# A scatter table moved from GpSimd to VectorE, a store moved to ScalarE, and stacked operands padded from 24 to 128 rows

**Trace summary.** How to read it: one execution, slowest core, us unless ns; L and a number is a source line. 1 busy time by engine, 2 the same in 40 slices (tenths; PEclk the granted TensorE clock), 3 DMA queues, 4 the chain that set the end, 5 groups by cost and what they waited for, 6 DMA issues and landing times. The chain is left out here.

```text
span 993.1 us, 19090 instructions
## 1 busy us (share of the span) xinstructions
PE 898.3 (90%) x7675; PEld 769.1 (77%) x7675; DVE 563.6 (57%) x1064; ACT 551.4 (56%) x948; POOL 88.7 (9%) x102
## 2 busy tenths in 40 slices
PE   4945689999999999999999999999999999955895
PEld 3524479898889898989888888889898989844564
DVE  2795455656564656555656565655556565624563
ACT  2512166767566656666666666665657575741331
POOL 0021000000000000000000000000000000184670
PEclk8975799999999999999999999999999999996955
DMA  6019557575656566766676667666665664532141
GB/s 176 7 40 251 150 126 172 123 172 134 157 137 154 148 144 155 152 160 139 160 151 159 139 163 151 160 140 160 144 167 127 170 117 94 113 87 63 48 124 35
DMA packets 70263, 133.32 MB, mean 134 GB/s; under 512 B 24097, under 2 KB 53449, under 8 KB 70089
## 3 DMA queue, kind: packets, MB, share of 16 engines
q1 hardware_dynamic: 66784, 124.53, 52.8%
q0 software_dynamic: 2048, 7.34, 2.7%
q10 hardware_dynamic: 1344, 0.23, 0.2%
HBM read 52.59 MB, written 5.57 MB: 59 GB/s over the span
## 5 line engine op out<-in xcount | busy, mean ns | idle before, releaser
L1264 ACT ACTIVATE probsT<-ps_T 125x448 f32<-125x448 f32 x384 | 195.2, 544 | 176.7 <-PE ps_T L1138 176.6
L1365 DVE CUSTOM_DVE_ANT_0 scores<-ps_scores,mask_sb 112x1500 f32<-112x1500 f32 x128 | 219.7, 1717 | 80.1 <-PE ps_scores L1127 72.9
L1138 PEld LDWEIGHTS ps_T<-ident,scores 112*125 112x125 f32 x1536 | 200.2, 188 | 16.9 <-ACT probsT L1264 2.7
L1138 PE MATMUL ps_T<-ident,scores 112*125 112x112 f32 x1536 | 207.6, 271 | 1.5 <-ACT probsT L1264 1.2
L1254 ACT ACTIVATE scores<-scores,shift 112x1500 f32<-112x1500 f32 x128 | 197.1, 1540 | 0.0
L1115 PE MATMUL ps_proj<-wkvT,room 128*125 128x256 f32 x1152 | 159.4, 289 | 6.3 <-DVE v_sb L1343 6.3
L1107 PE MATMUL ps_proj<-room,wkvT 128*128 128x500 f32 x576 | 158.6, 412 | 5.4 <-DVE room L1348 3.3
L1152 PE MATMUL ps_out<-probsT,v_sb 125*32 125x112 f32 x3072 | 159.6, 260 | 0.0
L1115 PEld LDWEIGHTS ps_proj<-wkvT,room 128*125 128x125 f32 x1152 | 146.5, 189 | 15.1 <-DVE v_sb L1343 6.5
L1152 PEld LDWEIGHTS ps_out<-probsT,v_sb 125*32 125x32 f32 x3072 | 144.2, 110 | 15.5 <-issue 10.6
L1352 DVE SCALAR_TENSOR_TENSOR room<-ps_proj,xbk,room 128x500 fp32r<-128x500 f32 x96 | 70.8, 738 | 125.2 <-ACT room L1249 125.2
(11 more groups left out here) (251 smaller groups left out, 587.5 us busy)
## 6 DMA issues: line engine op xcount, KB each, us to landing
k_stack<-room SPq DMA_DIRECT2D x384, 187.5 KB, 4.0
ctx_rows<-in_ctx SPq DMA_DIRECT2D x48, 500.0 KB
mask_sb<-in_mask_BxSxS_ff SPq DMA_DIRECT2D x32, 328.1 KB
q_stack<-q_hi SPq DMA_DIRECT2D x32, 112.0 KB, 5.4
q_hi<-k_stack SPq DMA_DIRECT2D x4, 448.0 KB, 3.8
q_lo<-k_stack SPq DMA_DIRECT2D x4, 448.0 KB, 4.0
q_stack<-q_lo SPq DMA_DIRECT2D x16, 112.0 KB, 5.5
x_sb<-in_x SPq DMA_DIRECT2D x1, 896.0 KB, 6.5
```

The costliest lines, as they stand in the source:

```text
L1138: last = nc.tensor.transpose(ps_T[0:LT, (TB * t + k) % 2, j * PN:(j + 1) * PN], scores[:, t % 2, (k * TC + j) * LT:(k * TC + j + 1) * LT], ...
L1264: nc.scalar.activation(probsT[:, t % 2, k * TC:(k + 1) * TC], ps_T[0:LT, (TB * t + k) % 2, 0:TC * PN].rearrange("p (j n) -> p j n", j=TC), ...
L1365: nc.vector.tensor_tensor_reduce(out=split(scores[:, t % 2], NC), in0=ps_scores[0:PN, :, 0:LC], in1=split(mask_sb[:, a], NC), scale=-1.0, ...
```

**Old kernel.**

| what | before |
|---|---|
| time, median of 3 (lowest to highest) | 991.91 us (989.51 to 992.74) |
| profiled execution, time / span | 994.79 us / 993.1 us |
| TensorE matmul busy, whole span | 898.3 us (90%) |
| VectorE, ScalarE, GpSimd busy | 563.6, 551.4, 88.7 us |
| mean granted TensorE clock | 0.934 |

**Reference program.**

```python
# x: (16, 56, 256); D = H = 256, NS = 2048, E = 8 experts, top 2
x = layernorm(x + attn(x))
x = layernorm(x + xattn(x, ctx))          # 16 batches, the last one matters here
xt = x.reshape(-1, H)                     # 896 tokens
logits = clip(xt @ gate_w.T, -50, 50)
top_w, top_idx = top_k(logits, 2)
rw = softmax(top_w)
weighted = (softmax(expert_atom_weights) @ atoms) * sigmoid(importance)   # (E, NS)
vals = einsum('tk,tks->ts', rw, weighted[top_idx])
xg = xt[:, mask_idx % H]                                     # gather
contrib = segment_sum((xg * vals).T, mask_idx // H, H)       # scatter
out = layernorm(x + xt @ W.T + contrib.T)
```

**Change tried.** The table is written by VectorE between the score operations of the last batch, two tiles a step. Both transposes of half 0 stand in the first slot of that batch, and ScalarE issues the stores of the transposed tokens behind its own copies (for both halves). On GpSimd the wait for the stacked keys moves behind the first three gathers. `w_stack` and the two share stacks have 128 rows and are cleared by GpSimd, so that rows 24 to 127 are zero; the copies into them wait for the clearing. From tile 25 (`POOL_FROM`) of the 32 on, the low part is formed by GpSimd, after the gathers of half 1, and no longer by VectorE.

```diff
+                nc.gpsimd.memset(keep["w_stack"][:].bitcast(F32), 0.0).then_inc(const_set, 1)
+                pool.wait_ge(const_set, 5)
...
-UNITS_LAST = [([("T", 0, 0)], [("T", 1, 0)], []), ([("L", 0, 0)], [("L", 1, 0)], []), ([], [], [("C", 0, 0)]), ([], [], [])]
+UNITS_LAST = [([("T", 0, 0), ("T", 1, 0)], [], []), ([("L", 0, 0)], [("L", 1, 0)], []), ([], [], [("C", 0, 0)]), ([], [], [])]
...
-        "c_stack": take("room", HALF, rows=EST * E),
+        "c_stack": take("room", HALF),
...
-def rows_on_gpsimd(nc, pool, keep):
-
-    e, steps = expert_room(keep), keep["row_steps"]
-    pool.wait_ge(steps, 2)
-    pool.wait_ge(keep["channels"], 2)
-    for j in range(NST):
-        nc.gpsimd.tensor_scalar(e["pick_r"][:, j], e["channel_row"], e["row_f"][:, j:j + 1], None, ALU.is_equal).then_inc(steps, 1)
+def table_on_vector(nc, dve, keep, j):
+
+    e = expert_room(keep)
+    if j == 0:
+        dve.wait_ge(keep["channels"], 2)
+        dve.wait_ge(keep["row_steps"], 2)
+    nc.vector.tensor_scalar(e["pick_r"][:, j], e["channel_row"], e["row_f"][:, j:j + 1], None, ALU.is_equal).then_inc(keep["row_steps"], 1)
...
+        nc.scalar.wait_ge(keep["stack_cleared"], h + 1)
         nc.scalar.activation(shares_stack(keep, h)[0:E], bank[0:E, 0:HALF], ACT.Copy).then_inc(keep["c_hi_ready"], 1)
...
-                store_transposed(sp, io, keep, 0)
...
-                for p in range(NP):
-                    pool.wait_ge(k_in[p], 16 * STACK * B)
-                rows_on_gpsimd(nc, pool, keep)
+                nc.gpsimd.memset(shares_stack(keep, 0).bitcast(F32), 0.0).then_inc(keep["stack_cleared"], 1)
                 pool.wait_ge(keep["x2T_stored"][0], 16)
                 for j in range(NST):
+                    if j == XG_EARLY:
+                        for p in range(NP):
+                            pool.wait_ge(k_in[p], 16 * STACK * B)
...
+                            if u == ("T", KT - 1, 0):
+                                store_transposed(act, io, keep, 0)
...
                     if t == 0:
                         rows_on_vector(nc, dve, keep)
+                        dve.wait_ge(unit_in_psum, units_before(last, 1))
+                    for j in range(NST * t // NP, NST * (t + 1) // NP):
+                        table_on_vector(nc, dve, keep, j)
...
-        "w_stack": sb("w_stack", [EST * E, NS], F32R),
+        "w_stack": sb("w_stack", [P, NS], F32R),
...
+POOL_FROM = NST + 9
...
-        keep["c_stack1"] = sb("c_stack1", [EST * E, HALF], F32R)
+        keep["c_stack1"] = sb("c_stack1", [P, HALF], F32R)
...
-            return n < NST
+            return n < NST or n >= POOL_FROM
...
-                store_transposed(sp, io, keep, 1)
...
+                nc.gpsimd.memset(keep["c_stack1"][:].bitcast(F32), 0.0).then_inc(keep["stack_cleared"], 1)
...
                 for j in range(NST):
                     pool.wait_ge(prod_ready, j + 1)
                     gather_on_gpsimd(nc, pool, io, keep, 1, j)
+                for n in range(NST, len(UNIT)):
+                    low(n)
...
+                    if u == ("T", KT - 1, 0):
+                        store_transposed(act, io, keep, 1)
```

More of the change, by code:

```diff
@@ L623, in expert_room @@
     }
-XG_ROOM = 9
+XG_ROOM, XG_EARLY = 9, 3
 def half_of(h):
@@ L647, in load_indices, with store_transposed @@
                  allow_slow_non_contiguous=True).then_inc(keep["idx_col_in"], 16)
-def store_transposed(sp, io, keep, h):
-    sp.wait_ge(keep["x2T_full"], KT * (h + 1))
-    sp.dma_start(io["x2T"][h].rearrange("(m p) t -> p m t", p=P), expert_room(keep)["x2T"][:, KT * h:KT * (h + 1)]).then_inc(keep["x2T_stored"][h], 16)
+def store_transposed(act, io, keep, h):
+    act.wait_ge(keep["x2T_full"], KT * (h + 1))
+    act.dma_start(io["x2T"][h].rearrange("(m p) t -> p m t", p=P), expert_room(keep)["x2T"][:, KT * h:KT * (h + 1)]).then_inc(keep["x2T_stored"][h], 16)
 def gather_on_gpsimd(nc, pool, io, keep, h, j):
@@ L1558, in kept_later @@
         "col_ready": sem("col_ready"),
+        "stack_cleared": sem("stack_cleared"),
         "x2T_full": sem("x2T_full"),
@@ L1651, in _, with low @@
             def _(pool):
-                for n in range(NST):
+                nc.gpsimd.memset(keep["c_stack1"][:].bitcast(F32), 0.0).then_inc(keep["stack_cleared"], 1)
+                def low(n):
                     if on_pool(n):
@@ L1657, in _ @@
                         nc.gpsimd.tensor_tensor(prod_lo[:, n % BUFS], prod[:, n % BUFS], prod_hi[:, n % BUFS].bitcast(F32), ALU.subtract).then_inc(lo_pool, 1)
+                for n in range(NST):
+                    low(n)
                     if n == POW_AT:
```

**Effect.** New time over old: 0.9714, so faster.

The kernel with the change takes 962.45 us (median of 4, 959.29 to 964.11) against 990.71 us for the kernel before, run beside it: a ratio of 0.9714 (95% interval 0.9675 to 0.9753), some 28 us faster. The two profiled executions differ a little more, 993.1 us of span before and 962.3 us after.

What follows compares the result with a forecast made beforehand. The prediction took GpSimd's table and gathers to set the pace between last batch and feed-forward, and the lower clock to slow half 1: 992 - 15 + 1 - 2 - 9 = 967 us, range 957 to 979 us.

Steps and rivals of the forecast that it cites:

- The seam: Between last batch and feed-forward: table off GpSimd lets gathers end near 882 us, TensorE's idle time shrinks to about 4, 15 us gained.
- VectorE's table: In the last batch: sixteen 128x256 operations, some 0.4 us each, 6.5 us in gaps, about 1 us of that on the path.
- A higher clock at the start of the phase: At the feed-forward start, where the clock is at its lower level: a shorter idle time may save 2 us.
- The clock in half 1: After the wait for half 1's gathers: 128-row products likely bring the upper clock back some 6 us later, saving some 9 us.
- Seven low parts of half 1 on GpSimd: In half 1: handing seven low parts to GpSimd keeps VectorE off the path; no size of its own given.
- The strongest way to no gain: Clock falls in the short idle time, stays at 0.50 through half 0 too; with VectorE's table delaying scores, about 993 us.

**Why the prediction was right.**

The prediction named 967 us with 957 to 979 us, and 962.45 us was measured (ratio to the kernel before 0.9714, interval 0.9675 to 0.9753). The main cause of the gain is double: GpSimd no longer writes the scatter table, 14.4 us of work, ahead of its gathers, which (with three gathers moved ahead of a wait) cut TensorE's idle time between cross-attention and feed-forward from 19.4 to 2.9 us; and with the products padded to 128 rows the clock comes back while the second half of the tokens (half 1) is worked on, which shrank that half from 38.5 to 25.1 us. The two pieces add up: the kernel before with nothing but the padding was 13.3 us faster (976.86 against 990.16 us), and the changed kernel with 24 rows put back was still 16.3 us faster than before (973.91 us), 29.6 us together against 28.3 us measured for the whole change.

**The seam, 15 us forecast: right, 16.5 us measured.** The step was that GpSimd's 14.4 us of table, and then its sixteen gathers, hold the block open. The thirteen gathers behind the keys were to end near 882 us and ended at 882.95 us. With the table put back on GpSimd behind the wait for the keys, and everything else of the change kept, the idle time was 20.8 us and the kernel took 978.08 us. The store of the transposed tokens, issued earlier by ScalarE, mattered less: with it alone put back on SyncE the kernel took 966.96 us, and the last gather and TensorE's start both came 3.5 us later. So the gathers still time the start, even now. In all six traces TensorE begins 3.4 to 3.6 us after the last gather is issued (900.11 to 903.66 us before, 882.95 to 886.33 us after), while its idle time varies from 1.2 to 20.8 us.

**VectorE's table, 1 us on the path forecast: right, 1.2 us.** The sixteen operations took 5.2 us in all, against 14.4 us on GpSimd, and most fell into gaps. The last 45 us of the batch, counted from one and the same copy, took 44.0 to 44.1 us in the three traces with the table on GpSimd and 45.3 us after the change. What lengthened the batch shows in this group of the profile after, the exponentials on ScalarE:

```profile
L1257 ACT ACTIVATE scores<-scores,shift 112x1500 f32<-112x1500 f32 x128 | 197.1, 1540 | 1.5 <-DVE shift L1370 1.5
```

Before, ScalarE waited 0.0 us in front of them. The first two tables, 1.02 us together, stand ahead of a score operation that ScalarE was about to need. With the table back on GpSimd and the rest as changed, 0.5 of the 1.5 us were still there.

**A higher clock at the start of the phase, 2 us forecast: wrong.** The granted clock fell to 0.50 behind an idle time of 2.9 us just as it had behind 19.4 us, and from the start of the phase to the return of half 1 both kernels took 39.7 us. A shorter pause is not a pause without a price: the saving was nil.

**The clock in half 1, 9 us forecast as more likely than not: right in kind, too small; 13.4 us measured.** The step assumed that TensorE falls to the lower clock behind the wait for the gathers and comes back some 6 us later once its products have 128 rows. It fell in both kernels. After the change it was at 1.00 again in 932 to 936 us, some 6 to 10 us from the return of half 1 at 926.06 us; before, it was 0.50 from 944 to 980 us. The size went wrong in two places. The stretch was counted as 28 us of work, but from 6 us behind 944 us to 982 us there are 32. And the term priced the clock alone, while the padding shortens the work at the same clock too. These lines show one tile each (a product with the weights of the experts, four scatter matmuls, and the start of the next product); before, at granted clocks of 1.00 and 0.50:

```profile
924.93 0.47 PE L1694 MATMUL psC<-room,w_stack 24*128 24x448 f32 x1
925.33 1.08 PE L1703 MATMUL psC<-k_stack,room 128*128 128x448 f32 x4
926.34 0.46 PE L1694 MATMUL psC<-room,w_stack 24*128 24x448 f32 x1
...
967.77 0.74 PE L1694 MATMUL psC<-c_stack,w_stack 24*128 24x448 f32 x1
968.44 1.86 PE L1703 MATMUL psC<-k_stack,room 128*128 128x448 f32 x4
970.23 0.74 PE L1694 MATMUL psC<-c_stack,w_stack 24*128 24x448 f32 x1
```

And after, at 0.50 and 1.00, with the wait for VectorE's layer norm of half 0 between them:

```profile
928.67 0.74 PE L1710 MATMUL psC<-c_stack,w_stack 128*128 128x448 f32 x1
929.21 1.85 PE L1719 MATMUL psC<-k_stack,room 128*128 128x448 f32 x4
930.86 0.53 PE L1710 MATMUL psC<-c_stack,w_stack 128*128 128x448 f32 x1
...
939.82 0.47 PE L1710 MATMUL psC<-c_stack,w_stack 128*128 128x448 f32 x1 [2.60 <-DVE prod L1843]
...
944.91 0.37 PE L1710 MATMUL psC<-c_stack,w_stack 128*128 128x448 f32 x1
945.12 0.98 PE L1719 MATMUL psC<-k_stack,room 128*128 128x448 f32 x4
945.93 0.37 PE L1710 MATMUL psC<-c_stack,w_stack 128*128 128x448 f32 x1
```

From start to start a tile takes 1.41 us at the upper clock and 2.46 us at the lower one with 24 rows, and 1.02 and 2.19 us with 128 rows (the one of 2.19 us, the only whole tile at 0.50 there, began behind a short wait). Of the 1.44 us between 2.46 and 1.02, then, some 1.05 go with the clock and 0.39 with the rows themselves. The weight loads show where the second part comes from: in half 1 before, the weights of a 24-row product begin to load together with the product (at most 0.01 us ahead of it), while after the change, from 928 to 947 us, nine of twelve begin 0.19 to 0.37 us ahead, under the matmul before; the other three stand behind a wait or a group of transposes. The half lost 13.4 us, and not more, because its first tiles still ran at 0.50 and the clock fell once more behind that 2.6 us wait.

The rows, not the other parts of the change, are what brings the clock back: with 24 rows and all else as changed, the profiled half took 38.6 us at 0.50; with 128 rows and all else as before, 24.0 us. One of the four executions with 24 rows took 964.64 us, 9 to 11 us less than the other three, and has no trace, so the long stretch at 0.50 is usual and not certain. Why zeros in the added rows have this effect is not shown; that the loads no longer break the stream of matmuls may be the reason, but no run separates the two.

**Seven low parts of half 1 on GpSimd (each product is split into a high and a low part), forecast as help that keeps VectorE off the path: not needed.** With padding alone and all low parts on VectorE the half took 24.0 us; with seven of them on GpSimd, where each takes 1.15 us against 0.62 us, it took 24.1 to 25.1 us in the three traces that have the padding too. No run changed this part alone, so a cost below 1 us stays open.

**The strongest way to no gain** was that the clock would stay at 0.50 through the first half of the tokens (half 0) too. It did fall at the seam, but was at 1.00 again from 896 us on, and half 0 took as long as before. The shorter tiles gained nothing there: TensorE had pauses in half 0 after the change (busy 2.65 of 4 us from 896 to 900 us), so other engines set its length.

The sum came out near partly by luck, because errors cancelled in part: 2 us too many for the start, and 1.5 and 4.4 us too few for the seam and half 1. Another 2.1 us of the 30.8 us between the two profiled executions lie ahead of the change's own work.

**What to carry to other kernels.**

Where a block ends only when every engine is done, look for the engine with the last long queue of small work (here indirect DMAs at 1.26 us each on GpSimd), and move whatever stands ahead of that queue to an engine that has gaps; with those 14 us and the wait ahead of them put back at its head, TensorE stood idle at the block's end for 20.8 us instead of 2.9. In a stretch where TensorE never pauses and yet runs at a granted clock of 0.50, don't read "busy" as "at its limit": look at what its matmuls were when the clock last rose, and try the same shape, even with rows of zeros. Compare the time from one tile to the next, too, at the same clock with either shape: here it showed gaps that the busy column does not. And look at which pauses come before each fall of the clock: the ones left here, 2.6 to 3 us long, each still cost a stretch at half speed.

**What the runs showed of the hardware that was not expected.**

- TensorE shows 4.00 busy us in each 4 us window for 36 us (944 to 980 us before the change), and the granted clock stayed at 0.50 (1.2 GHz), while the same stream of matmuls with 128 instead of 24 rows in one of five came back to 1.00 (2.4 GHz) some 6 to 10 us after its start. The Trainium skill, page TensorE: Matmul & The Clock Gate, section "What's actually happening", says that the lower clock is the default and that "activity releases the throttle"; this trace agrees for the padded kernel, and the unpadded one shows that a TensorE that looks fully busy in the profile may not be released.
- A tile of one 24-row product and four 128-row matmuls takes 1.41 us at the upper clock, and 1.02 us when the product is padded to 128 rows. The weights of the 24-row product begin to load only with the product itself, those of the 128-row one about 0.2 us ahead of it, under the matmul before.
- The long stretch at 0.50 is not a fixed property of the program: one of four executions with 24 rows took 964.64 us at a mean clock of 0.956, where the others took 973.80 to 975.64 us at 0.941 to 0.948. What differed there was not traced.
- Pauses of 2.6 to 3.0 us were followed by a fall of the clock, at the seam and twice in half 1. The length of the pause alone does not tell: with the rows put back to 24 the clock fell behind a pause of 1.22 us at the seam, and with the store put back on SyncE it fell behind one of 1.01 us in batch 15 but stayed at 1.00 behind one of 2.23 us in half 1.
- The same compare-and-write of 128x256 takes 0.90 us on GpSimd (14.44 us for 16) and 0.37 us on VectorE.
